# Zero fill by rows over seven batches, residual batch by batch, constants and a load moved, and products placed at the stage change

## The chip, the cores and the metric

One Trainium2 chip, one core of it. The metric is the device time of one execution in microseconds (us), as a median of several runs. Engines: PE (TensorE; PEld is its weight load), DVE (VectorE), ACT (ScalarE), POOL (GpSimd) and SP (SyncE), which here only issues DMAs. Names with a q (SPq, ACTq) are an engine's own queue of DMA issues.

## The reference, cut to what matters

Eight batches of 256 tokens of width 128 attend with 16 heads to 512 context rows; a router then sends each token to 2 of 8 experts:

```python
x = x + _L0_xattn_ref(_layernorm(x), ctx_1024, ctx_1024, mask, Wq, bq, Wk, bk, Wv, bv, Wo, bo)
x = x + _L0_ffn_ref(_layernorm(x), router_w, w1, w3, w2)
# attention
scores = einsum('bhqd,bhkd->bhqk', q, k) / sqrt(DH)
attn = softmax(where(mask, scores, -1e9)); ctx = einsum('bhqk,bhkd->bhqd', attn, v); out = ctx @ Wo.T + bo
# experts
top_vals, top_idx = top_k(x @ router_w, 2); importance = softmax(top_vals)
gate = silu(einsum('th,ehf->etf', x, w1)); up = einsum('th,ehf->etf', x, w3)
expert_out = einsum('etf,efh->eth', gate * up, w2)   # F = 256, weighed by importance
```

## The kernel before, in words

Two stages. The first is attention, batch by batch (`body(i)`, i = 0 to 7 on every engine, 32 steps each, all unrolled). The second runs 35 blocks of 128 (token, expert) pairs of batches 0 to 6 through their expert, then batch 7 densely through all eight.

In step s of batch i, PE does `chunk(i, s)` (L875: scores with the keys on partitions, for the exponentials of ACT, L1269), and `tile` (L855: scores with the queries on partitions, for the row maxima of DVE, L1451) 24 steps ahead, so from s = 8 on it is the tile of batch i + 1. Every fourth step `values` (L899) multiplies by V. The small steps (projections, transposes, router) have their places in a table written out by hand, the same for each batch.

A batch's scores need operands that go through DRAM. POOL `split` cuts q and k into three bf16 parts; SP `to_dram` writes them (L407, L411), `stacks_written` waits for them, `stack(n, g)` reads them back as kst and qst (L423, L425). Row maxima: when 16 tiles of a half batch are done, POOL `max_parts` splits them (L584 to L596), PE `turn_max` transposes them (L834, for the next batch at step 26 of this one), ACT copies them to nrow (L1261), and SP `max_rows` sends them into rows of qst by DMA (L433). `chunk(n, 0)` and `chunk(n, 16)` wait for those DMAs (`s_nst`). All these DMAs, and the zero fill, are issued by SP in the order of its program.

After the router, DVE and PE compute for each token its row in the DRAM tensor `x_slots` (8 experts x 1920 rows x 520 bytes); POOL `scatter(n)` writes the rows of batch n by four indirect DMAs (L661), in body n + 2. Rows that no token takes must be zero, so x_slots is first zero filled from the tile `blank`: before, by 24 DMAs of 128 x 2600 bytes in bodies 0 and 1 (L486), and `scatter(0)` waits for them all. Row numbers within an expert grow by at most 256 with each batch.

POOL also forms `res` = x + output bias (L648) for all batches in one instruction in body 0, behind it the constants of the router and the block table (L667 to L681), and then `max_parts(1, 0)`. DVE adds the attention's output to `res` in the body after.

x is loaded by three DMAs: batch 0, batches 1 and 2, and batches 3 to 7 (640 KB, L464). The first reader of the third part is DVE's `moments(0, 3)` at step 12 of body 0.

At the change from attention to experts PE reads the first block's expert number (L1107), waits for the block's rows (`turn_x`, L1113), and goes on with `up` (L1124, three products), `turn_hidden` (L1137) and `down` (L1148). ACT's Silu (L1390) and DVE (L1667) stand between.

## Time and profile before

| | us |
|---|---|
| median of 3 runs | 372.86 |
| lowest, highest | 370.49, 373.38 |
| profiled execution, its own time | 370.57 |
| span of its instructions | 368.7 |
| mean granted TensorE clock (of full) | 0.971 |
| PE, DVE, ACT, POOL busy | 333.1, 259.3, 223.3, 218.2 |

The profile lists one execution. The span is from the first to the last instruction; 1.9 us of the execution lie around it. Columns of its views are told with the rows below.

### The profile page before, as it was taken

What the parts mean: (1) busy time and instruction counts of PE and PEld (TensorE: products, weight loads), DVE (VectorE), ACT (ScalarE), POOL (GpSimd) and SP (SyncE); (2) the same over time, 40 slices, a digit from 0 to 9 for tenths busy, and PEclk for the clock granted to TensorE, in tenths of its full rate; (3) what the DMA queues carried; (4) which work ended last, traced back from release to release, by engine and by line L of the source; (5) the groups of instructions that cost most, each with busy time, mean ns of one, the idle gap of its engine ahead of it and who ended that gap; (6) DMA issues with size and microseconds to landing.
All of it is one profiled execution on the core that took longest, in us unless ns stands there. A gap on an engine that the chain in (4) does not pass through costs nothing. (4 is left out here: it accounts for less than half of the span.)

```text
span 368.7 us, 7091 instructions
## 1 busy us (share of the span) xinstructions
PE 333.1 (90%) x1924; PEld 160.8 (44%) x1925; DVE 259.3 (70%) x679; ACT 223.3 (61%) x484; POOL 218.2 (59%) x397
## 2 busy tenths in 40 slices
PE   2879797999979999999999999999777989999992
PEld 0334332233324434423333423333224767777992
DVE  5689676479758978887978788797282656655562
ACT  1214565577757887787787767776684545555330
POOL 6564189416363686677669542345550588888673
PEclk9999999699989999999999999999996999999997
DMA  6596797646794552733526226001322222231182
GB/s 189 181 231 180 228 280 244 210 130 233 243 282 109 174 154 50 217 97 106 179 73 166 67 73 193 3 7 40 81 80 51 73 60 74 73 89 58 41 250 66
DMA packets 42869, 49.19 MB, mean 133 GB/s; under 512 B 5053, under 2 KB 31549, under 8 KB 42701
## 3 DMA queue, kind: packets, MB, share of 16 engines
q1 hardware_dynamic: 38364, 41.79, 39.3%
q0 software_dynamic: 2016, 4.16, 3.5%
q10 hardware_dynamic: 2448, 2.75, 2.4%
q8 instruction: 19, 0.31, 0.4%
q14 instruction: 22, 0.17, 0.2%
HBM read 25.47 MB, written 23.02 MB: 132 GB/s over the span
## 5 line engine op out<-in xcount | busy, mean ns | idle before, releaser
L1451 DVE TENSOR_REDUCE nmax<-ps_s 128x1 f32<-128x512 f32 x247 | 161.9, 685 | 48.8 <-PE ps_s L855 46.7
L1269 ACT ACTIVATE probs<-ps_t 128x512 f32<-128x512 f32 x256 | 142.1, 600 | 48.2 <-PE ps_t L875 43.9
L875 PE MATMUL ps_t<-qst,kst 102*128 102x512 bf16 (+1 forms) x256 | 97.5, 387 | 3.2 <-DMA qst<-nrow 2.6
L855 PE MATMUL ps_s<-kst,qst 96*128 96x512 bf16 x247 | 95.3, 387 | 4.4 <-DMA qst<-q_stack 1.7
L899 PE MATMUL ps_pv<-probs,vx 128*32 128x512 f32 x512 | 69.8, 618 | 2.7 <-ACT probs L1269 2.5
L875 PEld LDWEIGHTS ps_t<-qst,kst 102*128 102x128 bf16 (+1 forms) x256 | 25.3, 100 | 66.4 <-ACT probs L1269 48.2
L773 POOL DMA_INDIRECT y_pairs<-probs,desty x35 | 35.6, 1019 | 14.8 <-DVE probs L1674 9.3
L855 PEld LDWEIGHTS ps_s<-kst,qst 96*128 96x128 bf16 x247 | 24.2, 98 | 42.5 <-DVE nmax L1451 31.7
L661 POOL DMA_INDIRECT x_slots<-pay,posi x28 | 28.0, 999 | 12.0 <-issue 9.7
L1667 DVE SCALAR_TENSOR_TENSOR probs<-probs,xb,ps_s 128x256 f32<-128x256 f32 x35 | 16.8, 480 | 14.8 <-ACT probs L1390 14.3
L564 POOL TENSOR_TENSOR rstd<-vareps,minus_half 128x2 f32<-128x2 f32 x16 | 11.4, 711 | 26.4 <-DVE vareps L1446 25.9
L1148 PE MATMUL ps_pv<-w_sb,probs 128*128 x140 | 24.4, 297 | 0.6 <-DVE probs L1674 0.4
L584 POOL TENSOR_TENSOR nsp<-nmax,zero 128x16 bf16<-128x16 f32 x16 | 3.4, 214 | 33.9 <-DVE nmax L1451 19.0
L1148 PEld LDWEIGHTS ps_pv<-w_sb,probs 128*128 128x128 f32 x140 | 18.5, 190 | 10.9 <-issue 10.5
L899 PEld LDWEIGHTS ps_pv<-probs,vx 128*32 128x32 f32 x512 | 10.2, 109 | 23.4 <-ACT probs L1269 12.7
L1390 ACT ACTIVATE probs<-ps_s 128x256 f32<-128x256 f32 x35 | 13.4, 383 | 11.3 <-PE ps_s L1124 11.3
L1661 DVE TENSOR_TENSOR xl<-ps_t,xh 128x128 fp32r<-128x128 f32 x35 | 10.2, 291 | 13.9 <-ACT xh L1384 13.7
L1124 PE MATMUL ps_s<-wh,xh 128*128 x35 | 17.7, 505 | 0.0
L584 POOL TENSOR_TENSOR ks<-kf,zero 128x512 bf16<-128x512 f32 x14 | 14.5, 1038 | 3.7 <-ACT kf L1248 3.5
L767 POOL TENSOR_SCALAR desty<-xb,valid,dump 128x1 int32<-128x1 f32 x35 | 11.8, 338 | 7.4 <-DMA xb<-x_slots 5.7
L624 POOL TENSOR_TENSOR selm<-sel 128x16 bf16<-128x16 f32 x7 | 1.5, 217 | 24.6 <-DVE sel L1511 24.6
L1275 ACT ACTIVATE raw<-ps_pv 128x512 f32<-128x512 f32 x16 | 9.6, 597 | 8.5 <-PE ps_pv L899 8.5
(213 smaller groups left out, 561.0 us busy)
## 6 DMA issues: line engine op xcount, KB each, us to landing
x_slots<-blank SPq DMA_DIRECT2D x24, 325.0 KB, 4.0
kst<-k_stack SPq DMA_DIRECT2D x15, 384.0 KB, 5.3
qst<-q_stack SPq DMA_DIRECT2D x15, 384.0 KB, 6.5
k_stack<-ks SPq DMA_DIRECT2D x7, 384.0 KB, 2.8
xb<-x_slots SPq DMA_DIRECT2D x35, 65.0 KB, 2.0
wst<-in_w SPq DMA_DIRECT2D x8, 256.0 KB, 2.9
ctx_sb<-in_ctx_t SPq DMA_DIRECT2D x7, 256.0 KB, 4.1
k_stack<-ks SPq DMA_DIRECT2D x7, 256.0 KB, 2.9
```

Of the source, the lines that this page charges most:

```text
L584: return pool.tensor_tensor(dst, src, z.to_broadcast(list(src.shape)), ALU.add)
L661: pool.indirect_dma_start(out=xd[:, :], out_offset=bass.IndirectOffsetOnAxis(ap=posi[:, n % 2, 2 * t + k:2 * t + k + 1], axis=0), in_=pay[ ...
L773: pool.indirect_dma_start(out=yd[:, :], out_offset=bass.IndirectOffsetOnAxis(ap=desty[:, b % NYB:b % NYB + 1], axis=0), in_=yb[b % NYB], i ...
L855: ins = pe.matmul(bank[:, :], qst[par][0:ROWS, e, p, t * P:(t + 1) * P], kst[par][0:ROWS, p, :], start=True, stop=not masked)
L875: ins = pe.matmul(bank[:, :].rearrange("k (e q) -> k e q", e=2), kst[par][0:rows, p, ks_], qst[par][0:rows, :, p, :], start=True, stop=not ...
L899: ins = pe.matmul(ps_pv[32 * j:32 * j + 32, :], vx[par][:, kc, J * g + j].rearrange("k e d -> k (e d)"), probs[(4 * k + j) % NPR][:, :], s ...
L1124: ins = pe.matmul(u_bank[b % 2][:, :], y[b % 2][:, :], w[:, e, :, :].rearrange("p o g f -> p (o g f)"), start=(k == 0), stop=(k == 2))
L1148: ins = pe.matmul(ps_pv[:, 0:D], ht[b % 2][:, f * P:(f + 1) * P], w2_sb[:, e, f, :].rearrange("p o d -> p (o d)"), start=(f == 0), stop=(f ...
L1269: act.activation(probs[c % NPR][:, :], ps_t[bank_of(c)[0]][:, :], ACT.Exp, scale=SCALE).then_inc(s_exp, 1)
L1390: act.activation(sg[b % 2], u_bank[b % 2][:, 0:F], ACT.Silu).then_inc(s_sg, 1)
L1451: dve.tensor_reduce(nmax[:, g, 2 * t + e, j:j + 1], s_bank(n, s)[:, :], AX.X, ALU.max, negate=True).then_inc(s_max, 1)
L1667: dve.scalar_tensor_tensor(hd[b % 2], sg[b % 2], xb[:, b % NXB, D:D + 1], u_bank[b % 2][:, F:2 * F], ALU.mult, ALU.mult).then_inc(s_hd, 1)
```

## The change

- The zero fill is cut by rows: `blanks(k, first, last)` fills rows 256 k to 256 k + 255 of the experts first to last - 1, two experts to a DMA (256 pieces of 1040 bytes, 266 KB). Bodies 0 to 6 issue four such DMAs each, two ahead of `max_rows(i + 1, 0)` and two behind `stack(i + 2, 0)`; body 6 issues four more for the last 128 rows (pieces of 520 bytes). There are 32 DMAs in all in place of 24, with the same bytes. `scatter(n)` waits for the rows of its own batch only.
- `residual_bias` is cut into eight, one a body, and DVE's `residual(n)` waits for its own part.
- `constants()` goes to the end of POOL's head, behind `max_parts(0, 0)`.
- The third load of x goes behind `stack(1, 0)` in SP's head, ahead of the second load of the mask. DVE waits for it at step 12 of body 0.
- PE issues six bf16 products of 512 columns, whose result is not used, ahead of `turn_x(0)` and four ahead of `turn_x(1)`.

```diff
@@ SP, head
                 next_ctx(2, 0)
-                sp.dma_start(x_sb[:, 3 * QT:NT, :], x_v[:, 3 * QT:NT, :]).then_inc(s_x[2], 16)
                 sp.wait_ge(s_fst, 32)
                 sp.wait_ge(s_snd, 32)
                 to_dram(1)
                 max_rows(0, 0, 0)
                 stacks_written(1)
                 stack(1, 0, 1)
+                sp.dma_start(x_sb[:, 3 * QT:NT, :], x_v[:, 3 * QT:NT, :]).then_inc(s_x[2], 16)
                 sp.dma_start(mask_sb[:, 2:B], mask_v[:, 2:B]).then_inc(s_mask, 16)
@@ SP, zero fill
-            def blanks(first, last):
-                for n in range(first, last):
-                    e, h = n // 3, n % 3
-                    sp.dma_start(xd[e * REGION:(e + 1) * REGION, :].rearrange("(p h r) d -> p h (r d)", h=3, r=5)[:, h],
-                                 blank[:, :, :].rearrange("p r d -> p (r d)")).then_inc(s_xz, 16)
+            def blanks(k, first, last):
+                rows = 2 if k < MAXB // 2 else 1
+                for e in range(first, last, 2):
+                    slots = xd.rearrange("(e q) d -> e q d", q=REGION)[e:e + 2, 2 * P * k:2 * P * k + rows * P, :]
+                    sp.dma_start(slots.rearrange("e (p r) d -> p e (r d)", r=rows),
+                                 blank[:, 0:2 * rows, :].rearrange("p (e r) d -> p e (r d)", r=rows)).then_inc(s_xz[k], 16)
@@ SP, body
-                if i < 2:
-                    blanks(12 * i, 12 * i + 4)
                 if early(i, 5):
                     next_ctx(i + 3, 1 - par)
                 if early(i, 6):
                     to_dram(i + 2)
                     stacks_written(i + 2)
-                if i < 2:
-                    blanks(12 * i + 4, 12 * i + 8)
+                if early(i, 7):
+                    blanks(i, 0, E // 2)
                 if early(i, 7):
                     max_rows(i + 1, 0, 1 - par)
                 if early(i, 6):
                     stack(i + 2, 0, par)
-                if i < 2:
-                    blanks(12 * i + 8, 12 * i + 12)
+                if early(i, 7):
+                    blanks(i, E // 2, E)
+                if i == 6:
+                    blanks(MAXB // 2, 0, E)
@@ POOL
-            def residual_bias():
+            def residual_bias(n):
                 pool.wait_ge(s_ob, 1)
-                for n in range(3):
-                    pool.wait_ge(s_x[n], 16)
-                pool.tensor_tensor(res[:, :, :], x_sb[:, :, :],
+                pool.wait_ge(s_x[min((n + 1) // 2, 2)], 16)
+                ts = bass.ts(n, QT)
+                pool.tensor_tensor(res[:, ts, :], x_sb[:, ts, :],
...
             def scatter(n):
-                if n == 0:
-                    pool.wait_ge(s_xz, 16 * 24)
+                for k in ((n,) if n < B - 2 else (n, n + 1)):
+                    pool.wait_ge(s_xz[k], 16 * (E // 2))
@@ POOL, head
                 max_parts(0, 0)
+                constants()
@@ POOL, body
-                if i == 0:
-                    residual_bias()
-                    constants()
+                residual_bias(i)
@@ PE, experts
+                def bridge(count):
+                    for n in range(count):
+                        pe.matmul(h_bank[0][:, :], onesb[:, :], kst[1][:, n, :], start=True, stop=True)
                 load_expert(0)
+                bridge(6)
                 turn_x(0)
+                bridge(4)
                 turn_x(1)
@@ DVE
-                if n == 0:
-                    dve.wait_ge(s_resx, 1)
+                dve.wait_ge(s_resx, n + 1)
...
+                    if s == at_["moments1"][0] and not later(i):
+                        dve.wait_ge(s_x[2], 16)
```

## Rows read from the trace of the kernel before

**Rows 1.** The page: busy time by engine, and granted clock by slice.

```profile
PE 333.1 (90%) x1924; PEld 160.8 (44%) x1925; DVE 259.3 (70%) x679; ACT 223.3 (61%) x484; POOL 218.2 (59%) x397
...
PEclk9999999699989999999999999999996999999997
```

**Rows 2.** PE's timeline: start, length, line, names, count, idle before and releaser.

```profile
45.05 0.39 PE L855 MATMUL ps_s<-kst,qst 96*128 96x512 bf16 x1 [1.73 <-DMA qst<-q_stack]
...
51.97 0.38 PE L875 MATMUL ps_t<-qst,kst 102*128 102x512 bf16 x1
...
61.48 0.39 PE L875 MATMUL ps_t<-qst,kst 102*128 102x512 bf16 x1
...
64.32 0.37 PE L834 MATMUL ps_a<-identb,nsp 128*24 128x128 bf16 x2 [2.24 <-POOL nsp L584]
...
71.66 0.38 PE L875 MATMUL ps_t<-qst,kst 102*128 102x512 bf16 x1
...
103.85 0.39 PE L875 MATMUL ps_t<-qst,kst 102*128 102x512 bf16 x1 [2.55 <-DMA qst<-nrow]
...
134.17 0.38 PE L875 MATMUL ps_t<-qst,kst 102*128 102x512 bf16 x1
...
158.69 0.39 PE L875 MATMUL ps_t<-qst,kst 102*128 102x512 bf16 x1
158.91 0.38 PE L855 MATMUL ps_s<-kst,qst 96*128 96x512 bf16 x1
...
163.69 0.38 PE L875 MATMUL ps_t<-qst,kst 102*128 102x512 bf16 x1
```

**Rows 3.** Windows: stretch, its length, busy by engine, clock, DMA share, GB/s.

```profile
44.00:46.00 2.00, 0.94 (x7) 0.37 (x11) 0.52 (x1) 1.08 (x3) 1.61 (x7) 1.00 1.10 304
46.00:50.00 4.00, 4.00 (x30) 1.76 (x26) 3.17 (x8) 2.67 (x7) 3.77 (x5) 1.00 0.95 232
```

**Rows 4.** Timelines of DVE and POOL around 60 us, and POOL's wait for sel.

```profile
59.28 0.69 DVE L1451 TENSOR_REDUCE nmax<-ps_s 128x1 f32<-128x512 f32 x1 [0.40 <-PE ps_s L855]
...
43.91 0.21 POOL L584 TENSOR_TENSOR nsp<-nmax,zero 128x16 bf16<-128x16 f32 x1 [10.54 <-DVE nmax L1451]
...
55.82 4.53 POOL L648 TENSOR_TENSOR res<-x_sb,obias 128x2048 f32<-128x2048 f32 x1
...
62.78 0.22 POOL L584 TENSOR_TENSOR nsp<-nmax,zero 128x16 bf16<-128x16 f32 x1
...
POOL selm L624 <- DVE sel L1511: 24.6, 7, 6.7
```

**Rows 5.** SP's timeline of DMA issues.

```profile
30.54 0.44 SPq L464 DMA_DIRECT2D x_sb<-in_x  x1
...
48.11 1.48 SPq L433 DMA_DIRECT2D qst<-nrow  x2
...
97.89 2.04 SPq L486 DMA_DIRECT2D x_slots<-blank  x4
99.97 1.60 SPq L433 DMA_DIRECT2D qst<-nrow  x2
...
122.85 1.79 SPq L411 DMA_DIRECT2D k_stack<-ks  x3
130.52 1.59 SPq L433 DMA_DIRECT2D qst<-nrow  x2
```

**Rows 6.** The change to the experts: timelines of PE and ACT.

```profile
279.16 0.47 PE L1113 MATMUL ps_t<-ident,xb 128*128 128x128 f32 x1 [1.52 <-DMA xb<-x_slots]
...
280.52 0.78 PE L1124 MATMUL ps_s<-wh,xh 128*128 x1
...
281.20 1.28 ACT L1390 ACT_TABLE_LOAD   x1
...
286.68 0.48 PE L1124 MATMUL ps_s<-wh,xh 128*128 x1
...
340.14 0.48 PE L1124 MATMUL ps_s<-wh,xh 128*128 x1
```

More of the change, by code:

```diff
@@ L260, in xattn_ffn_kernel @@
         s_x2h = sem("s_x2h"); s_x2c = sem("s_x2c"); s_lp = sem("s_lp"); s_lg = sem("s_lg")
-        s_cst = sem("s_cst"); s_blank = sem("s_blank"); s_xz = sem("s_xz")
+        s_cst = sem("s_cst"); s_blank = sem("s_blank"); s_xz = [sem(f"s_xz{n}") for n in range(B)]
         s_gap = sem("s_gap"); s_tgap = sem("s_tgap"); s_sel = sem("s_sel"); s_gate = sem("s_gate")
@@ L641, in weights @@
                 pool.tensor_copy(pay[n % 2][:, :, :, D], gate[:, ts, :]).then_inc(s_pay, 1)
-            def residual_bias():
+            def residual_bias(n):
                 pool.wait_ge(s_ob, 1)
-                for n in range(3):
-                    pool.wait_ge(s_x[n], 16)
-                pool.tensor_tensor(res[:, :, :], x_sb[:, :, :],
-                                   obias[:, :].rearrange("p (o d) -> p o d", o=1).to_broadcast([P, NT, D]),
+                pool.wait_ge(s_x[min((n + 1) // 2, 2)], 16)
+                ts = bass.ts(n, QT)
+                pool.tensor_tensor(res[:, ts, :], x_sb[:, ts, :],
+                                   obias[:, :].rearrange("p (o d) -> p o d", o=1).to_broadcast([P, QT, D]),
                                    ALU.add).then_inc(s_resx, 1)
             def scatter(n):
-                if n == 0:
-                    pool.wait_ge(s_xz, 16 * 24)
+                for k in ((n,) if n < B - 2 else (n, n + 1)):
+                    pool.wait_ge(s_xz[k], 16 * (E // 2))
                 pool.wait_ge(s_pos, n + 1)
```

## The prediction

> **What bounds the kernel now.** I read first the page's busy shares and granted clock. PE is busy 90% of the span, no other engine above 70%, and the clock is at its upper level, 2.4 GHz, but for four slices: the 8th, 12th, 31st and last [rows 1]. So two things can be won before the end: time in which PE stands still, and time in which it runs at the lower level, 1.2 GHz. Second, PE's own timeline, for its long waits [rows 2]: 1.73 us at 43.3 us for the read of `stack(1, 0)`; 2.24 us at 62.1 us for POOL's `max_parts(1, 0)`; 2.55 us at 101.3 us for the row maxima of batch 2, which come by DMA. The first two low slices lie right behind the second and third wait. Third, the same timeline as a ruler. From `chunk(n, 0)` to `chunk(n + 1, 0)` batch 3 takes 163.69 - 134.17 = 29.52 us; batch 1 takes 103.85 - 71.66 = 32.19 and batch 2 takes 134.17 - 103.85 = 30.32. From chunk 26 to the next batch's first chunk, batch 3 takes 163.69 - 158.69 = 5.00 us and batch 0 takes 71.66 - 61.48 = 10.18 [rows 2]. Fourth, the change of stage: PE waits 1.52 us for the first block's rows and then works at half clock through most of the 31st slice [rows 1, 6].
>
> Each of these lies on PE's path, which the last scatter, the expert blocks and the end follow, so what PE gets there I take to reach the end in full.
>
> **The wait at 62 us.** POOL starts `max_parts(1, 0)` at 62.78 us, though the sixteenth maximum is there at 59.28 + 0.69 = 59.97. Ahead of it in POOL's queue stand the residual, 4.53 us from 55.82 on, and the constants, 60.35 to 62.78, 2.4 us [rows 4]. The change leaves one eighth of the residual there: 4.53 / 8 = 0.6 us, more for the fixed part of an instruction, at most 0.7. POOL is then free near 56.5 us and the maximum is late, not POOL. `max_parts` starts at about 60.0 us, 2.8 us earlier; its wait was 2.24 us, so it is gone. The clock then has no reason to fall here. What is next late? Batch 3 shows the same steps with nothing ahead of them, so the stretch should take its 5.00 us. Gain: 10.18 - 5.00 = 5.18 us.
>
> The constants cost nothing in their new place: POOL waits there 10.54 us for maxima, up to 43.91 us [rows 4]. Without that cover they would cost their 2.4 us. The other seven parts of the residual, 0.6 to 0.7 us each, stand ahead of a wait for DVE's `sel`, 24.6 us in seven times, 3.5 us on average [rows 4], so I price them at nothing; uncovered they would be 7 x 0.7 = 4.9 us at worst. DVE's seven new waits are for a part that POOL formed a body before: nothing.
>
> **The wait at 101 us.** SP issues four blanks from 97.89 to 99.93 us and the maxima of batch 2 only then, 99.97 to 101.57; PE goes on at 103.85, 2.28 us after the last issue [rows 2, 5]. In batch 2 SP has nothing to do from 124.64 us to 130.52, when it issues the same maxima, and PE reads them at 134.17 without a wait. Under the change batch 1 has two blanks there, and none ahead of its `to_dram`, so SP comes to the maxima several us earlier. I take batches 1 and 2 to become like batch 3: 32.19 - 29.52 = 2.67 and 30.32 - 29.52 = 0.80 us, the second being the low clock behind the wait. Gain: 3.47 us. Lower bound 2.6, if a third of a us in each batch's first steps and part of the clock stay.
>
> **The zero fill in bodies 2 to 6.** Two blanks now stand ahead of the maxima in every body. Issue: 2.04 / 4 = 0.51 us each [rows 5]; with twice the pieces perhaps 0.65, so 1.3 us for two. Moving them: 532 KB at the 304 GB/s of the stretch that moved the mask in pieces of 512 bytes [rows 3] is 1.75 us. They begin once k_stack has landed, by about 127 us in batch 2's time, and are moved by 129.5, a us before 130.52. Nothing, then. The two behind `stack(i + 2, 0)` delay the following `stack` by 1.75 us, which is needed some 20 steps later. Scatters now wait for fills of two bodies before. Uncovered, a pair costs at most its 1.3 us of issue in each of bodies 2 to 5, 5.2 us.
>
> **The load of x.** It frees 0.44 us of SP with its gap, about 0.6 us [rows 5], ahead of the stacks of batch 1, so `stack(1, 0)` comes 0.6 us earlier and the 1.73 us wait shrinks by that. But x now stands ahead of the mask and `stack(1, 1)` in the same queue, at a time when the DMA engines are full (share 1.10 and 0.95 up to 50 us [rows 3]). 640 KB at 304 GB/s are 2.15 us. Behind them stand the maxima `max_rows(0, 1)`, issued 48.11 to 49.59 us; `chunk(0, 16)` reads them at 51.97 without a wait [rows 2, 5]. They will land 2.15 - 0.6 = 1.5 us later, and PE wants them 0.6 us earlier. By the 2.28 us above they land by 51.87, so the slack is 0.1 us or more; I take 0.5. New wait: 1.5 + 0.6 - 0.5 = 1.6 us, net of the 0.6 gained a loss of 1.0 us. Bounds: a gain of 0.6 (queue not full behind 50 us) and a loss of 1.5. DVE's new wait for x at step 12, near 49 us, finds it landed by about 46.
>
> **The ten products.** The trace of before has none there. Six of 512 columns fit ahead of `turn_x(0)`: chunks and tiles of that width follow one another at about 0.22 us (158.69 and 158.91 [rows 2]), so 1.3 us in a wait of 1.52 us [rows 6]. Four more, 0.9 us, lie between 279.3 and `turn_x(1)`, 1.2 us later. They cost nothing then; if both were late, 0.5 us. What they give: PE is idle 0.3 us in place of 1.52, so the clock should hold. The first three blocks, from 280.52 to 286.68 us, take 6.16 us, mostly at 1.2 GHz (the 31st slice [rows 1]). The 31 blocks behind take (340.14 - 286.68) / 31 = 1.72 us each, so three are 5.17: a gain of 1.0 us [rows 6]. ACT's table load for Silu, 281.20 to 282.48, doesn't move with the clock, so I go no higher; none is the lower bound, if the clock falls all the same.
>
> **The sum.** 5.18 + 3.47 - 1.0 + 1.0 = 8.65 us. The profiled execution took 370.57 us, so its like takes 361.9. That execution was 2.3 us under the median of 372.86. I take the same 8.65 us from the median: 364.2 us.
>
> **The rivals.**
>
> 1. *The maxima of batch 0 aren't late.* For it: they are two small DMAs, and the stack ahead of them might drain sooner. Against: the DMA shares. Gain 8.65 + 1.6 = 10.25: 362.6 us.
>
> 2. *A clock loss stays or a new one comes.* The new wait of 1.6 us before chunk 16 follows one of 1.1 us, and the falls of before came behind waits of 2.24 and 2.55 us, while 1.73 us had none [rows 1, 2]. A fall costs 0.8 (batch 2) to 1.3 us; or the products don't hold the clock, 1.0. Gain 7.35: 365.5 us.
>
> 3. *Every body pays a little.* The maxima's DMAs share HBM with the fills, and each of bodies 1 to 5 loses about 1 us, as there is little slack: issue ends at 132.11 and PE reads at 134.17, 2.06 us later [rows 2, 5]. 5 us lost: 369.2 us, within 1%. The Trainium skill (DMA: Bandwidth & Descriptors, section "Latency and other measured facts") says that an HBM access takes 0.2 us on average and 2 us under high load. The rows here show 2.28 us at most from issue to use behind four fills; by the rule the calmer bodies 0 and 1 would win and bodies 2 to 6 lose.
>
> 4. *The fills before the maxima become the bound, slower than before.* If a pair took SP or the DMA engines until after 132 us in body 2's time, every one of bodies 1 to 5 would have what batch 1 has now: a wait of 2.55 us and the clock behind it, 2.67 + 0.80 = 3.47 us. 5 x 3.47 = 17.3, less 8.65: 381.5 us. It decides once a pair takes over 5 us from 127 on. Against: four fills of before, 1.3 MB, are through in about 4 us at 97.89 to 103.85.
>
> **How the numbers follow.** Forecast 0.57; rivals 0.18, 0.14, 0.07 and 0.04. The range takes in the first two rivals, the runs' own spread (2.4 us under the median) and the bounds: 360.5 to 367.5 us. 1% is 3.7 us, about what a measurement can tell from no change. Faster is the forecast with rivals 1 and 2 and a little less for their tails: 0.88; within 1%, rival 3 and the tails: 0.08; slower 0.04.
>
> **What would show it.** `max_parts(1, 0)` straight behind its maximum and no wait of PE at `turn_max` in batch 0; 5.0 us from chunk 26 to the next batch; batches 1 and 2 at 29.5 us; a wait of 1.1 us for q_stack near 44 us and a new one of about 1.6 before `chunk(0, 16)`; full clock from batch 0 to the end but for the last slice; three blocks in 5.2 us. Wrong would be a batch 3 longer than 29.52 us (rivals 3 and 4), a fall of the clock in batch 0 or at the experts, or waits of POOL for x_slots.

## The result, and the profile after

| | us |
|---|---|
| changed kernel, median (lowest to highest) of 4 runs | 362.86 (359.76 to 369.52) |
| kernel before on the same chip, 4 runs | 371.68 (369.73 to 373.38) |
| ratio, 95% interval | 0.968 [0.961, 0.975] |
| profiled execution of the changed kernel, its time and its span | 359.76, 358.0 |
| the same file again, 6 runs, and the kernel before beside it, 11 runs | 364.0 (360.22 to 370.66), 372.37 |
| ratio of that | 0.975 [0.970, 0.981] |

The medians are over all runs, the ratios over the undisturbed ones only, so it is ratios that are compared below. The forecast, 364.2 of 372.86, is a ratio of 0.977. The change is faster, and by more than forecast in the first comparison: the two executions that its ratio rests on, 359.76 and 360.18, lie under the low end of 360.5. In the repetition the gain is smaller, 2.5%, and the two intervals overlap.

The page of the changed kernel: busy time, and the clock by slice.

```profile
PE 327.5 (91%) x1933; PEld 158.9 (44%) x1935; DVE 259.8 (73%) x679; ACT 222.8 (62%) x484; POOL 219.3 (61%) x404
...
PEclk9999999999999999999999999999999999999997
```

Nine more products (the trace lacks one of the ten), and yet 5.6 us less of PE than in [rows 1]: the three stretches at the lower clock are gone, and only the one in the last slice is left.

PE's timeline of the changed kernel, to be read beside [rows 2].

```profile
42.71 0.39 PE L855 MATMUL ps_s<-kst,qst 96*128 96x512 bf16 x1 [0.88 <-DMA qst<-q_stack]
...
50.94 0.39 PE L875 MATMUL ps_t<-qst,kst 102*128 102x512 bf16 x1 [1.16 <-DMA qst<-nrow]
...
60.16 0.39 PE L875 MATMUL ps_t<-qst,kst 102*128 102x512 bf16 x1
...
60.70 0.28 PE L834 MATMUL ps_a<-identb,nsp 128*24 128x128 bf16 x2
...
65.06 0.38 PE L875 MATMUL ps_t<-qst,kst 102*128 102x512 bf16 x1
...
94.52 0.38 PE L875 MATMUL ps_t<-qst,kst 102*128 102x512 bf16 x1
...
123.88 0.38 PE L875 MATMUL ps_t<-qst,kst 102*128 102x512 bf16 x1
```

`turn_max` at 60.70 has no wait in brackets, where [rows 2] had 2.24; chunk(2, 0) at 94.52 has none either, where it had 2.55. The wait for q_stack is down from 1.73 to 0.88, and one of 1.16 for nrow is new ahead of chunk 16, as forecast in kind.

The timelines of POOL and then of DVE in the changed kernel around 55 us, beside [rows 4].

```profile
42.49 0.22 POOL L585 TENSOR_TENSOR nsp<-nmax,zero 128x16 bf16<-128x16 f32 x1 [8.27 <-DVE nmax L1458]
...
54.67 0.72 POOL L649 TENSOR_TENSOR res<-x_sb,obias 128x256 f32<-128x256 f32 x1
58.73 0.21 POOL L585 TENSOR_TENSOR nsp<-nmax,zero 128x16 bf16<-128x16 f32 x1 [3.34 <-DVE nmax L1458]
```

```profile
57.96 0.69 DVE L1458 TENSOR_REDUCE nmax<-ps_s 128x1 f32<-128x512 f32 x1 [0.40 <-PE ps_s L855]
```

The eighth of the residual takes 0.72 us (forecast: at most 0.7), POOL is through at 55.4 and then waits 3.34 us for DVE, whose sixteenth maximum ends at 57.96 + 0.69 = 58.65. `max_parts(1, 0)` starts 0.08 us behind it. The constants left POOL with a wait of 8.27 us there.

SP's issues in the changed kernel, beside [rows 5].

```profile
38.65 0.45 SPq L470 DMA_DIRECT2D x_sb<-in_x  x1
39.14 0.98 SPq L471 DMA_DIRECT2D mask_sb<-in_mask  x1
40.16 3.58 SPq L423 DMA_DIRECT2D kst<-k_stack  x1
43.78 0.43 SPq L425 DMA_DIRECT2D qst<-q_stack  x1
45.77 1.48 SPq L433 DMA_DIRECT2D qst<-nrow  x2
...
87.76 0.89 SPq L487 DMA_DIRECT2D x_slots<-blank  x2
90.82 1.60 SPq L433 DMA_DIRECT2D qst<-nrow  x2
...
120.17 1.58 SPq L433 DMA_DIRECT2D qst<-nrow  x2
```

Two blanks take 0.9 to 1.2 us to issue (forecast 1.3), and in batch 1 SP now stands still for two us ahead of `max_rows`, from 88.65 to 90.82. Behind x and the mask SP is held up for 3.58 us at the issue of kst, where most take 0.42 us. I read that as a full queue; no view shows how full it is. The windows of [rows 3] in the changed kernel (stretch, its length, busy by engine, clock, DMA share, GB/s) go with it: the shares have risen from 1.10 and 0.95.

```profile
44.00:46.00 2.00, 2.00 (x16) 0.58 (x9) 1.25 (x3) 1.11 (x3) 1.76 (x4) 1.00 1.21 295
46.00:50.00 4.00, 3.78 (x26) 1.82 (x24) 3.07 (x7) 2.67 (x7) 3.84 (x4) 1.00 1.06 258
```

The change of stage in the changed kernel: PE, then ACT, beside [rows 6].

```profile
268.13 1.24 PE L1199 MATMUL ps_t<-kst,onesb 128*128 128x512 bf16 x5 [0.16 <-issue]
269.21 0.27 PE L1113 MATMUL ps_t<-ident,xb 128*128 128x128 f32 x1
269.32 1.03 PE L1199 MATMUL ps_t<-kst,onesb 128*128 128x512 bf16 x4
...
270.29 0.49 PE L1124 MATMUL ps_s<-wh,xh 128*128 x1
...
275.37 0.48 PE L1124 MATMUL ps_s<-wh,xh 128*128 x1
```

```profile
270.85 1.28 ACT L1397 ACT_TABLE_LOAD   x1
```

Three blocks take 275.37 - 270.29 = 5.08 us in place of 6.16.

**The ruler.** From here on I measure by ACT's 256 exponentials: the start of number 0, 32, 64 and so on. What stands ahead of number 0 I call the head. An exponential starts 0.4 to 0.9 us behind its chunk, so single batches differ a little from [rows 2]: batch 2 of before is 30.32 us by chunks and 30.83 by exponentials. "Rest" is from the start behind batch 7 to the end of the span. Every row of the table is one profiled execution. Low clock means stretches at 1.2 GHz, start and length, without that of the last slice.

| kernel | first exp. | batch 0 | 1 | 2 | 7 | rest | low clock |
|---|---|---|---|---|---|---|---|
| before | 35.21 | 36.96 | 32.11 | 30.83 | 25.68 | 92.20 | 63.8 (6.8), 104.7 (3.4), 278.8 (6.8) |
| changed | 33.72 | 31.86 | 29.88 | 29.35 | 26.16 | 91.15 | none |
| e1 POOL part alone | 40.44 | 32.78 | 30.74 | 31.10 | 25.68 | 91.30 | 25.5 (6.8), 104.0 (3.4), 281.5 (3.4) |
| e2 fill alone | 34.69 | 37.26 | 29.91 | 29.36 | 28.78 | 91.18 | 44.9 (3.4), 65.3 (3.4), 259.9 (6.8), 280.4 (3.4) |
| e3 x load alone | 40.11 | 39.41 | 31.02 | 29.97 | 25.69 | 92.70 | 25.1 (6.8), 52.4 (6.8), 72.8 (3.4), 284.5 (6.8) |
| e4 products alone | 38.22 | 38.62 | 32.48 | 31.79 | 29.06 | 91.06 | 25.8, 49.7, 70.2 (3.4 each), 107.8 (6.8), 268.2 (10.2) |
| e5 changed, again | 33.38 | 33.39 | 29.89 | 29.37 | 26.21 | 90.26 | 44.9 (3.4) |
| e6 ctx early | 34.77 | 33.08 | 29.88 | 29.36 | 27.63 | 90.37 | 53.6 (3.4), 255.0 (3.4) |
| e7 mask late | 39.55 | 31.38 | 29.88 | 29.37 | 26.21 | 90.72 | 24.9 (6.8) |
| e8 x load back | 39.56 | 31.87 | 29.88 | 29.37 | 26.21 | 90.15 | 28.1 (3.4) |
| e9 four fills ahead | 35.24 | 34.95 | 29.88 | 29.36 | 28.85 | 90.40 | 47.2 (3.4), 258.8 (6.8) |
| e10 last fills early | 40.39 | 35.39 | 29.88 | 29.36 | 26.19 | 91.10 | 25.6 (6.8), 59.7 (3.4) |
| e11 three DMAs moved | 33.42 | 31.72 | 29.87 | 29.36 | 26.20 | 90.71 | none |
| e12 and bk first | 33.44 | 30.66 | 29.88 | 29.37 | 29.46 | 90.94 | 250.8 (10.2) |
| e13 and waits turned | 33.91 | 34.23 | 29.87 | 29.36 | 25.67 | 91.49 | 45.6 (3.4) |
| e14 e6, no products | 34.99 | 31.61 | 29.89 | 29.36 | 26.18 | 90.78 | 272.4 (3.4) |
| e15 e6, POOL part undone | 33.13 | 36.64 | 29.91 | 29.36 | 27.60 | 91.24 | 52.2 (3.4), 257.0 (3.4) |
| e16 e6, old fill | 34.70 | 33.05 | 30.59 | 29.51 | 25.68 | 91.72 | none |
| e17 e13, two waits filled | 33.27 | 31.88 | 29.89 | 29.36 | 25.69 | 90.54 | none |
| e18 e13 again | 33.12 | 31.72 | 29.88 | 29.36 | 25.68 | 90.27 | none |

Batches 3 to 6 are not in the table: the fill adds 0.15 us to all four together, and they agree within 0.1 us each over all kernels, but for batch 3 of e9, 30.31 in place of 29.54. From before to changed the span falls by 10.7 us: head 1.49, batch 0 5.10, batches 1 and 2 3.71, rest 1.05, less 0.15 and less 0.48 in batch 7. Without the head it is 9.2 us.

### The profile page after: what moved, and what is told of

Read it like the earlier page. It is cut to its first block, busy times and chain, and to the rows that moved or that the text cites. A ratio compares the mean times of both kernels' runs of the same rounds, so it can differ in the third digit from the quotient of the medians.

```text
span 358.0 us, 7142 instructions
## 1 busy us (share of the span) xinstructions
PE 327.5 (91%) x1933; PEld 158.9 (44%) x1935; DVE 259.8 (73%) x679; ACT 222.8 (62%) x484; POOL 219.3 (61%) x404
## 4 chain that ended last, share of the span: by engine, by line
PE 64%; DMA 10%; POOL 6%; issue 6%; ACT 5%; DVE 5%; SPq 2%; ACTq 0%; POOLq 0%; DVEq 0%
PE ps_pv L899 17%; PE ps_t L875 12%; PE ps_s L855 12%; PE ps_s L1124 6%; PE ps_pv L1148 5%; ACT probs L1276 3%; DVE nmax L1458 2%; DMA x_sb<-y_pairs 2%; PE ps_b L817 2%; POOL x_slots L662 2%; PE ps_a L913 2%; PE ps_b L813 2%; DMA ctx_sb<-in_ctx_t 2%; DMA qst<-q_stack 1%; POOL y_pairs L773 1%
## 5 line engine op out<-in xcount | busy, mean ns | idle before, releaser
L875 PE MATMUL ps_t<-qst,kst 102*128 102x512 bf16 (+1 forms) x256 | 96.3, 382 | 1.8 <-DMA qst<-nrow 1.2
L855 PE MATMUL ps_s<-kst,qst 96*128 96x512 bf16 x247 | 94.2, 382 | 4.1 <-DMA qst<-q_stack 1.2
L899 PE MATMUL ps_pv<-probs,vx 128*32 128x512 f32 x512 | 68.2, 605 | 2.7 <-ACT probs L1276 2.5
L875 PEld LDWEIGHTS ps_t<-qst,kst 102*128 102x128 bf16 (+1 forms) x256 | 25.1, 100 | 62.5 <-ACT probs L1276 49.1
L1669 DVE TENSOR_TENSOR xl<-ps_t,xh 128x128 fp32r<-128x128 f32 x35 | 10.2, 291 | 13.9 <-ACT xh L1391 13.7
L1124 PE MATMUL ps_s<-wh,xh 128*128 x35 | 16.8, 480 | 0.0
L813 PE MATMUL ps_b<-ctx_sb,wk_sb 128*128 128x512 f32 x16 | 9.3, 663 | 5.3 <-DMA ctx_sb<-in_ctx_t 5.3
```

Source lines behind the costliest of these rows:

```text
L813: pe.matmul(ps_b[:, :], wk_sb[:, :], ctx_sb[par][:, :], start=True, stop=True).then_inc(s_kp, 1)
L855: ins = pe.matmul(bank[:, :], qst[par][0:ROWS, e, p, t * P:(t + 1) * P], kst[par][0:ROWS, p, :], start=True, stop=not masked)
L875: ins = pe.matmul(bank[:, :].rearrange("k (e q) -> k e q", e=2), kst[par][0:rows, p, ks_], qst[par][0:rows, :, p, :], start=True, stop=not ...
L899: ins = pe.matmul(ps_pv[32 * j:32 * j + 32, :], vx[par][:, kc, J * g + j].rearrange("k e d -> k (e d)"), probs[(4 * k + j) % NPR][:, :], s ...
L1124: ins = pe.matmul(u_bank[b % 2][:, :], y[b % 2][:, :], w[:, e, :, :].rearrange("p o g f -> p (o g f)"), start=(k == 0), stop=(k == 2))
```

## The experiments

**Each part alone, put into the kernel before.** The edits are the hunks of the diff.

e1, POOL's part:

```diff
-                    residual_bias()
-                    constants()
+                residual_bias(i)
```

> The kernel before with POOL's part alone: the residual in eight parts, the constants in the head. Theory (the terms add, each at its own place): no wait at turn_max in batch 0, chunk 26 to the next batch about 5.0 us in place of 10.2, batches 1 and 2 as before (32.1 and 30.8 us, with the 2.5 us wait for the maxima), span shorter by 5.2 us. Rival (the stall only moves): the 24 fills of bodies 0 and 1 are still there, and SP and the DMA engines bring batch 1's maxima late, a wait of 1 to 2 us at the start of batch 1; span shorter by 3 us or less.

Measured: 369.74 us, ratio 1.001 [0.993, 1.009].

e2, the fill by rows:

```diff
+                if early(i, 7):
+                    blanks(i, 0, E // 2)
                 if early(i, 7):
                     max_rows(i + 1, 0, 1 - par)
```

> The kernel before with the zero fill by rows alone. Theory: the wait at 101 us and the low clock behind it go, batches 1 and 2 take 29.5 us, batches 3 to 6 stay within 0.1 us of 29.5, 29.6, 28.2 and 28.5; batch 0 keeps its wait for POOL; span shorter by 3.5 us. Rival (every body pays): batches 3 to 6 longer by 0.3 us or more each.

Measured: 369.49, ratio 0.997 [0.985, 1.008].

e3, the load of x with DVE's wait:

```diff
                 stack(1, 0, 1)
+                sp.dma_start(x_sb[:, 3 * QT:NT, :], x_v[:, 3 * QT:NT, :]).then_inc(s_x[2], 16)
```

> The kernel before with the third load of x moved, alone (and DVE's wait for it). Theory by the two traces: the wait for q_stack shrinks from 1.7 to 0.9 us and a wait of about 1.1 us comes before chunk 16 of batch 0, so the exponential of chunk 16 is 0.1 us later counted from the first one; span the same within 0.3 us. By the prediction: 1.0 us longer. Rival (it is part of the unforeseen gain): the first exponential comes 1.5 us earlier, as in the changed kernel's trace, and the span is 1.5 us shorter.

Measured: 373.73, ratio 1.002 [0.989, 1.014].

e4, the ten products:

```diff
+                bridge(6)
                 turn_x(0)
+                bridge(4)
                 turn_x(1)
```

> The kernel before with the ten products alone. Theory: full clock from the last batch through the first blocks, three blocks in 5.1 us in place of 6.2, and about 1.5 us less from the last exponential to the fourth block; span shorter by 1.0 to 1.6 us. Rival (the products take PE's time or the clock falls all the same): no gain, clock at the lower level behind the products.

Measured: 374.7, ratio 1.005 [0.993, 1.018].

By their totals none of the four can be told from no change; the intervals are 0.8 to 1.3% to either side, 3 to 5 us. The table shows more. In e1, batch 0 is 4.2 us shorter than before, and in e2 batches 1 and 2 are 3.7 us shorter. In e4 the three blocks take 5.06 us at full clock, and from the end of the last exponential to the fourth block it is 8.69 us in place of 10.15, as expected. e1 also has something of its rival: a wait of 0.71 us for nrow in front of batch 1. e3 doesn't show what was expected: the wait for q_stack is 2.60 us and there is none before chunk 16. But e1, e3 and e4 reached the first exponential 3.0 to 5.2 us later than before, which their edits don't explain: that of e4 lies 250 us behind it. PE's timeline of e1 in the head:

```profile
27.12 2.05 PE L812 MATMUL ps_b<-ctx_sb,wk_sb 128*128 128x512 f32 x2 [3.92 <-DMA ctx_sb<-in_ctx_t]
```

PE stands still 3.92 us for batch 1's context and then works at the lower clock (2.05 us for two matmuls that take 1.10 in e8, below). In the changed kernel and in e5 that wait is 0.50 and 0.37 us. It goes with the execution, not with the edit: e2 has the same loads in its head as e1 and waits 0.20 us there; e10 has those of the changed kernel and waits 3.77.

**The changed kernel once more, and its head calmed.** e5 is the same file. e6 loads the second half of batch 1's context earlier:

```diff
+                load_ctx(1, 1)
                 for k, (t, a, cnt) in enumerate(reversed(TERMS[1])):
                     sp.wait_ge(s_split, k + 1)
...
-                load_ctx(1, 1)
                 sp.dma_start(wv_sb
```

> The changed kernel itself, once more, beside kernels that differ in one place. Theory (of the 10.7 us between the two first traces, 1.5 are luck of the head's loads and 9.2 the change): the first exponential anywhere from 33 to 40 us, and between it and the end 324 to 326 us where the kernel before has 333 to 335, ratio 0.975. Rival (all of it is the change): first exponential at 33.7 us in its profile as before, ratio 0.968.

> The changed kernel with one load moved: the context of batch 1 is issued in SP's head behind the zero rows instead of behind the first key stacks, 7 us earlier. Theory (PE's wait for this load, 0.6 to 3.9 us in the head of the traces so far, and the low clock behind it are what spreads the executions): no wait for ctx_sb in first_tiles, first exponential at 34 us or earlier in the profile, the spread of the runs halved, median 2 to 4 us under that of the changed kernel. Rival (the spread is from bk_sb and other first loads, or from the clock later on): same spread, same median.

Measured: e5 364.0 (360.22 to 370.66), 0.975 [0.970, 0.981]; e6 363.3 (360.62 to 365.79), 0.975 [0.969, 0.981]. From the first exponential to the end e5 takes 325.1 us, as expected. With the early context six runs spread over 5.2 us in place of 10.4, the median is lower by 0.7 us and not by 2 to 4, and the ratio stays. None of the nine traces with it shows a wait for batch 1's context. That the wait makes the spread is not shown: e7, without the early context, spreads over 4.2 us (four runs) and e11, with it, over 7.1 (six). Falls of the clock are another source of it: e5's batch 0 is 1.5 us longer than the changed kernel's, with a fall at 44.9 us behind this wait:

```profile
43.40 0.39 PE L855 MATMUL ps_s<-kst,qst 96*128 96x512 bf16 x1 [1.91 <-DMA qst<-q_stack]
```

**The loads of batch 0.** e7 puts the second load of the mask behind the maxima `max_rows(0, 1)`, e8 puts the load of x back where it was, both in the changed kernel:

```diff
-                sp.dma_start(mask_sb[:, 2:B], mask_v[:, 2:B]).then_inc(s_mask, 16)
...
                 max_rows(i, 1, par)
+                if i == 0:
+                    sp.dma_start(mask_sb[:, 2:B], mask_v[:, 2:B]).then_inc(s_mask, 16)
```

> The changed kernel with the second load of the mask issued behind the maxima of batch 0's second half, so that 768 KB fewer stand ahead of them. Theory (the 1.16 us wait before chunk 16 is the queue ahead of the maxima): that wait goes, chunk 16 comes about 1.1 us earlier counted from the first exponential (16.5 in place of 17.65 us), batch 0 takes 30.7 us in place of 31.9. Rival (the DMAs of the maxima are slow by themselves): the wait stays.

> The changed kernel with the load of x back in its old place. Theory: the wait for q_stack is 1.7 us again and the one before chunk 16 is gone, batch 0 within 0.3 us of 31.9, the rest the same. By the prediction's term: batch 0 shorter by 1.0 us.

Measured: e7 364.45, 0.976 [0.969, 0.982]; e8 366.44, 0.981 [0.972, 0.990]; both profiled executions had the long wait in the head, so the batches decide. e8's batch 0 is 31.87 us against 31.86: the move of x costs nothing net. The new wait at chunk 16 is gone in both e7 and e8, and the one for q_stack is longer, 1.42 and 1.91 us:

```profile
27.14 1.10 PE L813 MATMUL ps_b<-ctx_sb,wk_sb 128*128 128x512 f32 x2 [3.67 <-DMA ctx_sb<-in_ctx_t]
49.59 0.39 PE L855 MATMUL ps_s<-kst,qst 96*128 96x512 bf16 x1 [1.91 <-DMA qst<-q_stack]
```

These are all of e8's waits of PE for a DMA from 22 to 62 us: 1.91 there, against 0.88 + 1.16 = 2.04 in the changed kernel. In this pair the same time is waited, in one place or in two. Only e7, with the mask out of the way, makes the batch shorter, by 0.48 us, less than half of what was expected. In all six traces with the late mask the wait at chunk 16 is gone, and one for q_stack of up to 2.74 us (e13) is left in all but e17.

**More fills ahead of the maxima, and the last fills earlier.** e9 issues all four DMAs of a body ahead of `max_rows`; e10 issues the last four in body 5.

```diff
                 if early(i, 7):
-                    blanks(i, 0, E // 2)
+                    blanks(i, 0, E)
```

```diff
-                if i == 6:
+                if i == 5:
                     blanks(MAXB // 2, 0, E)
```

> The changed kernel with all four fills of a body ahead of the maxima max_rows(i + 1, 0), none behind the stack: the cost that rivals 3 and 4 of the prediction feared, doubled. Theory (SP and the DMA engines have several us of slack there): bodies 1 to 5 stay within 0.1 us of 29.9, 29.4, 29.6, 29.6 and 28.3. Rival (the slack is nearly used up by two): each of them 0.5 us or more longer, with a wait of PE for the DMA of nrow.

> The changed kernel with the fills of the last 128 rows of the experts (four DMAs of 520-byte pieces) in body 5 instead of body 6. Theory (body 7's extra 0.5 us comes from the fills that are still moving when scatter(5) starts): scatter(5) starts 0.3 us behind its row numbers as in the kernel before, and batch 7 takes 25.7 us unless the clock falls. Rival (the residual's part or the waits for s_xz cost it): batch 7 stays at 26.2 us.

Measured: e9 367.04 and e10 369.91, one execution each. Twice the fills ahead of the maxima cost one wait in all bodies, in front of batch 4:

```profile
159.31 0.39 PE L873 MATMUL ps_t<-qst,kst 102*128 102x512 bf16 x1 [1.12 <-DMA qst<-nrow]
```

Batch 3 is 0.76 us longer for it, and batches 1, 2 and 4 to 6 are not. So a pair doesn't bind, and twice as much just begins to. e10 left batch 7 at 26.19 us: the 0.5 us that batch 7 gained in length does not come from the last fills. The rest of e9's and e10's time is the wait for q_stack (3.42 us in e9) and for the context (3.77 us in e10), with falls of the clock in batch 0 of both and in batch 7 of e9.

**Three and four DMAs moved.** e11 is the changed kernel with the edits of e6, e7 and e10. e12 also issues the load of bk, the bias of the keys, ahead of that of wk, on ACT.

```diff
+                act.dma_start(bk_sb[:, :], bk.rearrange("(p o) -> p o", o=1)).then_inc(s_kpart, 16)
                 act.dma_start(wk_sb[:, :], wk_t).then_inc(s_wk, 16)
```

> The changed kernel with three DMAs moved: the context of batch 1 early, the mask late, the last fills in body 5. Theory: first exponential near 33 to 35 us, batch 0 between 30.5 and 31.4 us, batch 7 at 25.7 us, median 361.5 us or less where the changed kernel has 363 to 364, ratio to the kernel before 0.968 to 0.972. Rival (the waits return elsewhere): ratio 0.975 as the changed kernel.

> As e11, and the load of bk first in ACT's queue instead of third. In the traces so far ACT's first work waits for it until 6.3 to 8.9 us, 1 to 2 us beyond the rest. Theory: it lands by 6 us in every trace, first exponential 1 to 2 us earlier than in e11 where bk was late there, ratio 0.965 to 0.970. Rival (the 128 pieces of 4 bytes are slow wherever they stand and now hold up the context behind them): no gain or 0.5 us lost.

Measured: e11 361.32, 0.967 [0.960, 0.974]; e12 361.67, 0.962 [0.954, 0.971]. Both lie under the changed kernel's 0.975 of e5, but the intervals overlap. e11's batch 7 takes 26.20 us, not the 25.7 expected. In e12 bk is there by 3.6 us, in e11 by 6.4; but PE's first wait, for batch 0's context, ends at 6.13 us in place of 4.70, and the first exponential is where it was. That is e12's rival, without its loss. e12's batch 0 is the shortest of all, 30.66 us, but its profiled execution had a fall of the clock in batch 7 that cost 3.3 us.

**The waits in scatter turned.** The changed kernel's scatter waits first for the fill and then for the positions. The timelines of DVE and POOL in batch 7, of the changed kernel and then of the kernel before:

```profile
243.79 0.16 DVE L1535 CAST posi<-posf 128x4 int32<-128x4 f32 x1
```

```profile
244.72 0.96 POOL L662 DMA_INDIRECT x_slots<-pay,posi  x1 [2.77 <-issue]
```

```profile
253.95 0.16 DVE L1529 CAST posi<-posf 128x4 int32<-128x4 f32 x1
```

```profile
254.38 0.96 POOL L661 DMA_INDIRECT x_slots<-pay,posi  x1 [2.35 <-DVE posi L1529]
```

Before, the indirect DMA starts 254.38 - 254.11 = 0.27 us behind the positions and its releaser is posi; after, it starts 244.72 - 243.95 = 0.77 us behind, and its releaser is "issue": the wait stands in an instruction of its own ahead of it. e13 is e12 with the order turned, and e18 is e13 again:

```diff
+                pool.wait_ge(s_pos, n + 1)
                 for k in ((n,) if n < B - 2 else (n, n + 1)):
                     pool.wait_ge(s_xz[k], 16 * (E // 2))
-                pool.wait_ge(s_pos, n + 1)
```

> The changed kernel with four DMAs moved as in the run before (ctx of batch 1 earlier, mask later, last fills a body earlier, bk first), and in scatter the wait for positions stands ahead of the wait for the zero fill. Theory (the first wait of scatter is carried by its first indirect DMA, every other stands in an instruction of its own ahead of it; before, the carried one was the wait for positions): scatter(5) starts 0.3 us behind the positions instead of 0.77, PE waits 0.8 in place of 1.3 us for POOL's parts, and batch 7 takes 25.7 us in place of 26.2. Total 0.5 us less, 361.2. Rival (the fills themselves, or the longer program, delay POOL there): batch 7 stays at 26.2, total 361.7.

> The kernel of the run with the waits turned once more, as the neighbour of the kernel with products. Both theories: batch 7 at 25.7 us as before; batch 0 at 31 us without a fall of the clock behind the wait for q_stack and 33 to 34 with one; median 360.5.

Measured: e13 360.48 (357.88 to 364.5), 0.966 [0.960, 0.972]; e18 357.55 (356.56 to 361.93), 0.966 [0.961, 0.971]. DVE and POOL of e13:

```profile
246.35 0.16 DVE L1536 CAST posi<-posf 128x4 int32<-128x4 f32 x1
```

```profile
246.79 0.96 POOL L663 DMA_INDIRECT x_slots<-pay,posi  x1 [2.27 <-DVE posi L1536]
```

It starts 0.28 us behind again, and batch 7 takes 25.67 and 25.68 us. All eight traces in which the carried wait is that for the positions (before, e1, e3, e4, e16, e13, e17, e18) have 0.28 us there and then a wait of PE for POOL's parts of 0.82 to 0.84 us; the twelve others have 0.77 and 1.31 to 1.34. That settles the 0.5 us. As a total it can't be told from e12 (intervals overlap). What it may also change is how often the clock falls in batch 7: of the 12 executions with the longer wait 5 show a fall there, of the 8 with the shorter one does (e4). That is a count, not a proof.

**One part out of the changed kernel.** All three have the early context of e6, so that the head does not hide the result. e14 leaves out the products, e15 puts the residual and the constants back, e16 puts the old fill back.

```diff
-                bridge(6)
                 turn_x(0)
-                bridge(4)
                 turn_x(1)
```

> The changed kernel with ctx of batch 1 loaded earlier and without the ten products. Theory of the forecast: the clock falls at the change of stage, the first three blocks take 6.16 us again in place of 5.1, and the part behind batch 7 gets 1.0 longer. Rival (a wait of 1.5 us alone doesn't bring the clock down when nothing else has come before): the three blocks at full clock, 5.2 to 5.4 us, and no more than 0.3 us lost.

> The changed kernel with ctx of batch 1 loaded earlier, and POOL's residual and constants where they were before. Theory: the residual now waits for the third load of x, which is there by 48 us, so POOL is as late as before; wait of about 2.2 us at turn_max in batch 0, the clock falls behind it, batch 0 takes 5.2 us more (37 us), total 368.5. Rival (part of the 5.1 us came with the x load or the fills): batch 0 only 3 to 4 us longer.

> The changed kernel with ctx of batch 1 loaded earlier, and the zero fill as before. Theory: batch 1 takes 32.1 and batch 2 30.3 to 30.8 us again, 3.3 us together more, and batch 7 takes 25.7 us, 0.5 less; total 2.8 us more, 366. Rival (the wait at 101 us came from the clock fall of batch 0 and its shift): batches 1 and 2 stay at 29.9 and 29.4 us.

Measured: e14 363.29, 0.978 [0.972, 0.985]; e15 365.54, 0.983 [0.976, 0.990]; e16 363.89, 0.976 [0.967, 0.985]; e6 had 0.975. No total is clear of e6's interval; e15 is furthest off, by 0.7% of the 373 us of before, some 2.6 us. By the batches:

e15: POOL's residual stands ahead of the maxima again, and batch 0 takes 36.64 us, 3.6 more than e6's, 5.0 more than e14's. But only 1.3 us of that lies at POOL's place: from exponential 26 to the next batch it takes 6.30 us in place of 4.99. Up to exponential 16 it is already 2.1 and 2.4 us behind, with waits for q_stack (1.64 us) and nrow that vary in kernels with POOL's part as well.

```profile
52.26 0.61 PE L876 MATMUL ps_t<-qst,kst 102*128 102x512 bf16 x1 [2.31 <-DMA qst<-nrow]
64.90 0.27 PE L835 MATMUL ps_a<-identb,nsp 128*24 128x128 bf16 x2 [1.25 <-POOL nsp L585]
```

The wait at `turn_max` is only 1.25 us, where [rows 2] had 2.24, since PE came later itself: it had waited 2.31 us for nrow and run at the lower clock behind that. And no fall of the clock follows it. Over all twenty executions the stretch takes 6.30 to 10.26 us in the five without POOL's part (before, e2, e3, e4, e15), on average 8.57; with it 4.99 in thirteen, 5.17 in e16 and 5.78 in e1. The part is worth 1.3 to 5.3 us, as the clock happens to fall, on average 3.5.

e16: with the old fill batches 1 and 2 take 30.59 + 29.51 us, only 0.86 more than with the new one. The wait in front of batch 2 is there, half as long:

```profile
97.92 0.39 PE L874 MATMUL ps_t<-qst,kst 102*128 102x512 bf16 x1 [1.23 <-DMA qst<-nrow]
```

So my theory missed by 2.4 us. Over the five executions with the old fill (before, e1, e3, e4, e16) the two batches take 62.9, 61.8, 61.0, 64.3 and 60.1 us, on average 62.0; over the fifteen with the new one always 59.2 to 59.3. The fill is worth 0.9 to 5.0 us, as the queue happens to drain and the clock to hold; on average 2.8. Its other effect is that this spread is gone.

e14: the clock does fall without the products, for 3.4 us, half as long as before; three blocks take 5.71 us in place of 5.04 to 5.08. The theory's 6.16 was too high and the rival's 5.4 too low. In the five executions without products (before, e1, e2, e3, e14) the clock falls there each time and they take 5.71 to 6.29 us; in the fifteen with products, e4 included, it never does and they take 5.04 to 5.08. From the end of the last exponential to the fourth block it is 9.23 to 10.25 us without products and 8.51 to 8.89, on average 8.6, with them. The products are worth 0.6 to 1.6 us.

**Two waits of batch 0 filled.** e17 is e13 with products in PE's two waits:

```diff
+                if isinstance(n, int) and n == 1 and s == 0 and not masked:
+                    pe.wait_ge(s_max, s_free(n, s))
+                    keep_busy(6, s_bank(n, s))
...
+                if isinstance(n, int) and n == 0 and c == 16 and not masked:
+                    pe.wait_ge(s_exp, CH * n + c - bank_of(c)[1] + 1)
+                    keep_busy(4, ps_t[bank_of(c)[0]])
```

> The kernel of the run with the waits turned (four DMAs moved), and PE issues six products of 512 columns, whose result is not used, ahead of the wait for q_stack in batch 0 and four ahead of the wait for the maxima at chunk 16. Theory (the falls in batch 0 come behind these waits): idle there under 1.5 us, no fall between 40 and 70 us, batch 0 at 31 us; against its neighbour without the products, whose batch 0 takes 31 to 34 us, a median 1 us lower. Rival (the waits are not the cause, or the products come on top): a fall all the same, or batch 0 1 to 2 us longer than 31 from the products that are late.

Measured: 360.1 (358.31 to 361.47), 0.973 [0.969, 0.977], against 357.55 and 0.966 of e18 beside it.

```profile
41.30 1.47 PE L1075 MATMUL ps_s<-filler 128*128 128x512 bf16 x6
42.75 0.39 PE L859 MATMUL ps_s<-kst,qst 96*128 96x512 bf16 x1
...
49.66 1.03 PE L1075 MATMUL ps_t<-filler 128*128 128x512 bf16 x4
50.52 0.38 PE L882 MATMUL ps_t<-qst,kst 102*128 102x512 bf16 x1
```

The first six fill a wait: the tile behind them comes 9.48 us after the first exponential, in e18 9.88. The four stand where e18 had no wait, and cost: from that tile to exponential 16 it is 8.19 us against 7.69. Batch 0 takes 31.88 us against 31.72. Neither profiled execution had a fall, so they don't tell whether the products would have prevented one: that is open. A gain there is not.

## Why the prediction was right or wrong

**What failed.** The step that failed is the term for the load of x: a loss of 1.0 us was forecast, and it is 0.1. To exponential 16, batch 0 takes 17.53 us before and 17.65 after. The new wait at chunk 16 is there, 1.16 us and not 1.6, but the wait for q_stack shrank by 0.85 and not by 0.6; e8, with x back, gives the same batch. I had priced x's bytes as added ahead of the maxima. They had stood ahead of the stacks in the same queue before, and the same bytes in another order made another wait of about the same size.

The other terms came out close, but the sum moved further from the forecast. By place the two traces give 5.27 us in batch 0 behind exponential 26, 3.71 in batches 1 and 2 and 1.05 behind batch 7, less 0.17 in the rest of batch 0, 0.15 in batches 3 to 6 and 0.48 in batch 7: 9.2 us, where the sum said 8.65.

That alone doesn't leave the range. From the profiled 370.57 us the forecast was 361.9, and the profiled execution of the changed kernel took 359.76: 0.6 of these 2.2 us are the terms, and 1.5 are a shorter head, for which there was no term. It is luck of the loads: ACT's first work waits for bk until 8.25 us before and 6.34 after, but until 6.51 in e4, which has the head of before, and 8.89 in e8, which has that of the changed kernel. What made 360.18 of the other execution isn't known, as it has no trace. On top of that I added 2.3 us by going from the profiled execution to the median, and allowed the runs 2.4 us on the low side. The runs of one file spread over 10 us here (9.8 and 10.4 for the changed kernel, 14.4 for the kernel before beside e1). The repetition's ratio, 0.975, has my 0.977 in its interval; the first's, 0.968 [0.961, 0.975], does not.

**One trace as price and as measure.** The prices of the prediction and the 9.2 us come from the same execution of the kernel before, one in which the clock fell for 6.8 us behind POOL's wait and again at the experts. Over all executions POOL's part is worth 3.5 us and not 5.2 on average, the fill 2.8 and not 3.7. That the numbers of single terms agree so well is in part due to this; what the terms say of waits and causes doesn't hang on it.

**What held.**

- *The wait at 62 us*, 5.18 us: by the chunks of [rows 2] 10.18 us before and 65.06 - 60.16 = 4.90 after, 5.28. `max_parts` is released by its maximum, PE doesn't wait, the clock stays. e1 shows the same with this part alone (5.78 us, with a new wait of 0.71 for nrow), and e15 without it 6.30 us.
- *The wait at 101 us*, 3.47 us: by the chunks batches 1 and 2 go from 32.19 and 30.32 to 29.46 and 29.36 us, 3.69. The wait of 2.55 us is gone, as SP comes to the maxima two us before they are ready.
- *The constants*: nothing, in the wait of 8.27 us. DVE's seven waits for its parts of the residual: no trace of them in batches 3 to 6.
- *The fill in bodies 2 to 6*: nothing forecast, 0.15 us measured in batches 3 to 6.
- *The products*, 1.0 us: 1.08 in the three blocks. The range of 0.6 to 1.6 over executions holds the forecast and not its lower bound of none.

**What was missing.** 0.48 us in batch 7, because the change puts another wait ahead of the one for the positions in scatter, shown by e13 and by the split of eight and twelve executions. The forecast asked what hides each new wait, and never which instruction carries it.

**The rivals.** The first said that the maxima of batch 0 wouldn't be late, and they are; that its 362.6 us lies beside the median of 362.86 is luck. The second was real in some executions: a fall in batch 0 behind the wait for q_stack (e5, 1.91 us of wait, 1.5 us lost) or the one at chunk 16 (e6, e10, e15). The third is refuted: with the new fill batches 1 to 6 have one pace in fifteen executions, but for batch 3 of e9, where four fills stand ahead and the only wait is one of 1.12 us. The Trainium skill (DMA: Bandwidth & Descriptors, "Latency and other measured facts") gives 2 us for an HBM access under high load; as rival 3 read it, the bodies with fills would have grown by some 1 us each, and the traces disagree: batches 3 to 6 grew by 0.15 us together. The fourth, fills as the bound, is refuted by the same run: twice its load costs 0.8 us in one batch, where 3.47 in each was priced.

## What to carry to other kernels

Where parts of a change each move less than the runs spread, measure each by the stretch of the trace that it touches, and over several executions with and without it; the total of a run says little, and one trace of before has the clock falls of that execution in its prices. A load moved within a busy queue moved the wait here rather than adding one; the mask moved out of the rush (e7) made the batch shorter. When a wait is added ahead of another, look which of the two arrives last and keep that one where it stood.

## What the runs showed of the hardware

- An indirect DMA on POOL that carries the wait for the positions starts 0.28 us behind them (eight executions); with that wait in an instruction ahead of it, 0.77 us (twelve).
- Falls of PE's clock to 1.2 GHz came behind waits of PE of 1.57 (e1, at 103.5 us), 1.68 (e6), 1.91 (e5), 2.31 (e15) and 2.74 us (e13), but not behind 1.77 (e18), 1.91 (e8), 2.04 (e1, at 50.6 us) and 2.22 us (e10): in between, the length of one wait doesn't tell which it will be. The falls in batches 0 and 7 cost 1.4 to 3.4 us of the batch.
- The loads of the head land differently from run to run: the same wait for batch 1's context took PE 0.20 us in e2 and 4.38 us in e4, which have the head of before, and 0.37 us in e5 and 3.77 in e10, which have that of the changed kernel.
- One DMA issue on SP, behind the loads of x and the mask, took 3.58 us (kst at 40.16), where most take 0.42.
